# One product spreads all expert weights of a token group, and VectorE takes half of the first rounding

**Trace summary.** How to read it: one execution, slowest core, us unless ns; L and a number is a source line. 1 busy time by engine, 2 the same in 40 slices (tenths; PEclk the granted TensorE clock), 3 DMA queues, 4 the chain that set the end, 5 groups by cost and what they waited for, 6 DMA issues and landing times.

```text
span 86.1 us, 1302 instructions
## 1 busy us (share of the span) xinstructions
PE 81.3 (95%) x350; PEld 63.8 (74%) x350; DVE 65.6 (76%) x215; ACT 57.8 (67%) x129; POOL 43.6 (51%) x49
## 2 busy tenths in 40 slices
PE   5999999899999999999999999998999999999960
PEld 4747778576788888887888688885788888687950
DVE  0046799998999989997397897877897395983980
ACT  0568989997894686657998384789707874338600
POOL 7419795489792996659698769142540000000000
PEclk9999999999999999999999999999999999999999
DMA  0899950000000000000000000000000300200015
GB/s 19 199 343 399 403 210 0 0 0 4 0 0 8 4 0 0 0 0 0 0 0 0 0 0 8 0 4 0 0 0 0 122 0 0 92 30 0 8 61 183
DMA packets 2743, 4.51 MB, mean 52 GB/s; under 512 B 433, under 2 KB 1329, under 8 KB 2737
## 3 DMA queue, kind: packets, MB, share of 16 engines
q1 hardware_dynamic: 2160, 4.00, 12.8%
q10 hardware_dynamic: 576, 0.43, 1.7%
HBM read 3.38 MB, written 1.05 MB: 51 GB/s over the span
## 4 chain that ended last, share of the span: by engine, by line
PE 75%; DVE 8%; ACT 7%; DMA 5%; issue 2%; DVEq 0%
PE bank L930 12%; PE bank L932 11%; PE bank L931 11%; PE bank L1019 5%; PE bank L1014 5%; PE bank L1013 5%; DMA x_raw<-x_t 5%; PE bank L1056 5%; PE bank L1003 4%; PE bank L1067 3%; PE bank L1073 3%; PE bank L1068 3%; ACT own L344 2%; DVE gu L619 2%; ACT x_hi L319 1%
## 5 line engine op out<-in xcount | busy, mean ns | idle before, releaser
L237 POOL TENSOR_TENSOR h_lo<-h,h_hi 128x512 fp32r<-128x512 f32 x19 | 24.5, 1300 | 10.5 <-ACT h_hi L365 10.4
L930 PE MATMUL bank<-x_hi,win_hi 128*128 128x512 f32 x36 | 14.4, 401 | 0.3 <-DVE gu L619 0.3
L356 ACT ACTIVATE act_g<-bank 128x512 f32<-128x512 f32 x20 | 11.8, 597 | 3.7 <-PE bank L932 3.4
L931 PE MATMUL bank<-x_hi,win_lo 128*128 128x512 f32 x36 | 14.1, 392 | 0.0
L365 ACT ACTIVATE h_hi<-h 128x512 fp32r<-128x512 f32 x20 | 12.6, 630 | 2.3 <-DVE h L627 2.2
L932 PE MATMUL bank<-x_lo,win_hi 128*128 128x512 f32 x36 | 14.1, 391 | 0.0
L393 ACT ACTIVATE r_hi<-bank 128x512 fp32r<-128x512 f32 x16 | 9.2, 597 | 5.0 <-PE bank L1056 4.2
L636 DVE SCALAR_TENSOR_TENSOR r_lo<-bank,r_hi 128x512 fp32r<-128x512 f32 x16 | 10.7, 683 | 2.2 <-ACT r_hi L393 2.2
L627 DVE TENSOR_TENSOR h<-bank,gu 128x512 f32<-128x512 f32 x16 | 10.9, 683 | 0.9 <-PE bank L1003 0.9
L619 DVE TENSOR_TENSOR gu<-bank,act_g 128x512 f32<-128x512 f32 x16 | 10.8, 677 | 0.5 <-ACT act_g L356 0.5
L930 PEld LDWEIGHTS bank<-x_hi,win_hi 128*128 128x128 f32 x36 | 6.8, 188 | 3.2 <-issue 2.1
(11 more groups left out here) (122 smaller groups left out, 165.6 us busy)
## 6 DMA issues: line engine op xcount, KB each, us to landing
x_raw<-x_t SPq DMA_DIRECT2D x4, 256.0 KB, 6.6
sel_sb<-select SPq DMA_DIRECT2D x1, 768.0 KB, 7.2
out<-x_raw SPq DMA_DIRECT2D x3, 256.0 KB, 2.1
w_raw<-w_t SPq DMA_DIRECT2D x2, 256.0 KB, 7.9
win_raw<-w_in ACTq DMA_DIRECT2D x3, 128.0 KB, 4.5
wdn_raw<-w_down SPq DMA_DIRECT2D x1, 320.0 KB, 7.7
win_raw<-w_in SPq DMA_DIRECT2D x2, 128.0 KB, 4.2
out<-x_raw SPq DMA_DIRECT2D x2, 128.0 KB, 2.0
```

The source lines that it names most:

```text
L237: p.tensor_tensor(h_lo[g % 2][:, c, :], h[g % 2][:, c, :], h_hi[g % 2][:, c, :].bitcast(f32), ALU.subtract).then_inc(h_lo_ready, 1)
L356: a.activation(act_g[:, c, :], g_bank(g, c)[:, :], ACT.Prelu, alpha=LEAK).then_inc(gate_ready, 1)
L930: t_.matmul(dst, w_hi, m_hi, start=True, stop=False)
L931: t_.matmul(dst, w_lo, m_hi, start=False, stop=False)
```

**Starting point.**

| | before |
|---|---|
| median of three runs | 88.67 us |
| profiled execution, its own time | 88.1 us |
| span of that profile | 86.1 us |
| TensorE (PE) busy | 81.3 us, 95% |
| weight loads (PEld) busy | 63.8 us, 74% |
| VectorE (DVE) busy | 65.6 us, 76% |
| ScalarE (ACT) busy | 57.8 us, 67% |
| GpSimd (POOL) busy | 43.6 us, 51% |
| TensorE's granted clock | 9 tenths or more in all 40 slices |

**Reference program.**

```python
# mixture: x is [2048, 128]; E = 8 experts of width M = 64, top 2; a shared expert of width 128
logits = (x @ wt.T + repeat(g @ wg.T)) / 2
scores = softmax(logits); topk_w, topk_idx = top_k(scores, 2); topk_w /= topk_w.sum(-1)
gp = leaky(einsum('th,ehm->etm', x, w_gate)); up = einsum('th,ehm->etm', x, w_up)
y_all = einsum('etm,emh->eth', gp * up, w_down)
y = (y_all[topk_idx] * topk_w).sum(1) + leaky(x @ sw_gate) * (x @ sw_up) @ sw_down
# feed-forward: 16 blocks of 32 units, each token keeps 4 blocks
mask = top 4 of softmax(y @ w_router + b_router)
h = relu(einsum('nd,ebd->neb', y, w1b) + b1b)
out = x + einsum('neb,ebd,ne->nd', h, w2b, mask) + b2
```

**Patch.** The hidden columns of the experts are put in another order on the host: every one of chunks 1 to 4 holds 16 units of each of the 8 experts, and row p of a chunk belongs to expert p mod 8. The spread weights are then the same for all four chunks, and one product for each group makes them (`weights(g)`), where there were four (`weight(g, 1)` to `weight(g, 4)`). The new product of a group waits until all four `times_weight` of the group before have read the bank. `sel_w` is 128 columns wide instead of 512. VectorE rounds the second half of the first group of `x` and the first piece of `win`; ScalarE rounds the first half of that group and no longer that piece. The lists of calls of TensorE, VectorE and ScalarE are in another order throughout, GpSimd's in four places.

```diff
-SEL_W, SEL_P, LAST_B1, SEL_COLS = (sum((EC * 128, HID, HID)[:i]) for i in range(4))
+SEL_W, SEL_P, LAST_B1, SEL_COLS = (sum((128, HID, HID)[:i]) for i in range(4))
...
-        sel_w = sb("sel_w", [128, EC * 128], f32r)
+        sel_w = sb("sel_w", [128, 128], f32r)
...
             def x_high(g):
+                part = HALVES[0] if g == 0 else slice(0, TOKENS)
                 act.wait_ge(x_in[g], 16)
-                a.activation(group(x_hi, g), group(x_raw, g), ACT.Copy).then_inc(x_hi_ready, 1)
+                a.activation(group(x_hi, g)[:, part], group(x_raw, g)[:, part], ACT.Copy).then_inc(x_hi_ready, 1)
...
             loads()
             x_high(0)
-            win_high(0)
             win_high(1)
...
             def times_weight(g, c):
-                dve.wait_ge(wb_ready, EC * g + c)
+                dve.wait_ge(wb_ready, g + 1)
...
+            def win0_high():
+                dve.wait_ge(win_in[0], 16)
+                v.tensor_copy(piece(win_hi, 0), piece(win_raw, 0)).then_inc(win0_hi_ready, 1)
+
+            def x0_half():
+                dve.wait_ge(x_in[0], 16)
+                v.tensor_copy(group(x_hi, 0)[:, HALVES[1]], group(x_raw, 0)[:, HALVES[1]]).then_inc(x0_half_ready, 1)
...
             clear_warm()
+            x0_half()
+            win0_high()
+            x0_low()
+            win0_low()
             router1_high()
-            x0_low()
             router1_low()
...
-            def weight(g, c):
-                i = EC * g + c
-                if c == 1:
-                    pe.wait_ge(w_row_ready, g + 1)
-                if i == 1:
+            def weights(g):
+                pe.wait_ge(w_row_ready, g + 1)
+                if g:
+                    pe.wait_ge(h_done, EC * g)
+                else:
                     pe.wait_ge(sel_w_ready, 1)
                     pe.wait_ge(gate_ready, EC)
-                else:
-                    pe.wait_ge(h_done, i - 1)
-                t_.matmul(w_bank[:, :], sel_w[:, (c - 1) * 128:c * 128], group(w_row, g),
-                          start=True, stop=True).then_inc(wb_ready, 1)
+                t_.matmul(w_bank[:, :], sel_w[:, :], group(w_row, g), start=True, stop=True).then_inc(wb_ready, 1)
...
             run_idle(10)
-            conditions()
+            first_hi(0, 0)
             first_hi(0, 1)
-            first_hi(0, 0)
-            route_group(0)
             first_lo(0, 0)
-            give_condition()
             first_hi(1, 1)
             first_lo(0, 1)
+            conditions()
+            route_group(0)
...
-            weight(2, 2)
-            ffn_up(0, 1)
+            gate(3, 2)
+            up(3, 2)
             penalise(0, 1)
             router2(1)
-            up(3, 1)
-            gate(3, 2)
+            ffn_down(0, 0)
             ffn_up(0, 2)
-            weight(2, 3)
-            ffn_down(0, 0)
+            weights(3)
+            penalise(0, 2)
+            ffn_up(0, 3)
             down(2, 0)
-            ffn_up(0, 3)
-            weight(2, 4)
-            up(3, 2)
-            penalise(0, 2)
-            penalise(0, 3)
-            weight(3, 1)
             down(2, 1)
...
     def columns(w):
-        return arr(w).transpose(1, 0, 2).reshape(D, E * M)
+        return arr(w).reshape(E, D, EC, 128 // E).transpose(1, 2, 3, 0).reshape(D, E * M)
...
-    expert_of = np.tile(np.repeat(np.eye(E, dtype=np.float32), M, axis=1), (2, 1))
+    expert_of = np.tile(np.eye(E, dtype=np.float32), (2, 128 // E))
```

More of the change, by code:

```diff
@@ L147, in build @@
         win_hi_ready, win0_lo_ready, win_lo_ready = sem("win_hi_ready"), sem("win0_lo_ready"), sem("win_lo_ready")
+        win0_hi_ready, x0_half_ready = sem("win0_hi_ready"), sem("x0_half_ready")
         later_hi_ready, later_lo_ready = sem("later_hi_ready"), sem("later_lo_ready")
@@ L224, in win_low @@
             def win_low(c):
-                pool.wait_ge(win_hi_ready, c + 1)
+                pool.wait_ge(win_hi_ready, c)
                 p.tensor_tensor(piece(win_lo, c), piece(win_raw, c), piece(win_hi, c).bitcast(f32),
@@ L270, in blocks @@
                                 ALU.subtract).then_inc(sel_p_ready, 1)
+            pads()
             clear()
-            pads()
             win_low(1)
@@ L288, in _ @@
             h_low(0, 4)
+            later_low(1)
             spread_weights(1)
-            later_low(1)
             h_low(1, 0)
@@ L297, in _ @@
             blocks()
+            later_low(2)
             spread_weights(3)
-            later_low(2)
             h_low(2, 0)
@@ L412, in _ @@
             x_high(0)
-            win_high(0)
             win_high(1)
             win_high(2)
+            gates(0, 0)
             win_high(3)
+            x_high(1)
             own_logits1(0)
-            x_high(1)
-            gates(0, 0)
             gates(0, 1)
@@ L422, in _ @@
             x_high(2)
+            gates(0, 2)
             exp1(0)
-            gates(0, 2)
+            own_logits1(1)
+            gates(0, 3)
             x_high(3)
-            gates(0, 3)
             gates(0, 4)
-            experts()
-            own_logits1(1)
             own_logits1(2)
             gates(1, 0)
+            experts()
             later_high(0)
+            gates(1, 1)
+            h_high(0, 0)
             own_logits1(3)
-            h_high(0, 0)
-            gates(1, 1)
+            gates(1, 2)
             h_high(0, 1)
-            gates(1, 2)
             h_high(0, 2)
-            exp1(1)
             gates(1, 3)
             h_high(0, 3)
+            exp1(1)
+            later_high(1)
+            gates(1, 4)
             h_high(0, 4)
-            gates(1, 4)
-            later_high(1)
-            h_high(1, 0)
             gates(2, 0)
             y_high(0)
-            b1_high()
+            later_high(2)
             gates(2, 1)
+            h_high(1, 0)
             own_logits2(0)
@@ L452, in _ @@
             h_high(1, 1)
+            gates(2, 3)
             exp2(0)
-            gates(2, 3)
+            b1_high()
             h_high(1, 2)
+            gates(2, 4)
             h_high(1, 3)
-            gates(2, 4)
+            gates(3, 0)
             h_high(1, 4)
-            gates(3, 0)
             h_high(2, 0)
+            gates(3, 1)
             pen_rows(0)
+            h_high(2, 1)
             y_high(1)
-            later_high(2)
             relus(0, 0)
-            gates(3, 1)
-            h_high(2, 1)
-            own_logits2(1)
+            gates(3, 2)
             relus(0, 1)
             h_high(2, 2)
+            own_logits2(1)
+            relus(0, 2)
             h_high(2, 3)
+            h_high(2, 4)
             exp2(1)
-            relus(0, 2)
-            h_high(2, 4)
+            h_high(3, 0)
             relus(0, 3)
-            h_high(3, 0)
-            gates(3, 2)
             y_high(2)
+            h_high(3, 1)
             gates(3, 3)
-            h_high(3, 1)
+            h_high(3, 2)
             own_logits2(2)
+            gates(3, 4)
             pen_rows(1)
-            h_high(3, 2)
             exp2(2)
+            h_high(3, 3)
             relus(1, 0)
             relus(1, 1)
-            gates(3, 4)
-            h_high(3, 3)
+            h_high(3, 4)
             relus(1, 2)
-            h_high(3, 4)
-            pen_rows(2)
             relus(1, 3)
             y_high(3)
+            pen_rows(2)
+            own_logits2(3)
             relus(2, 0)
+            exp2(3)
             relus(2, 1)
-            own_logits2(3)
-            exp2(3)
             relus(2, 2)
@@ L723, in router2_low @@
                     .then_inc(rt_lo_ready, 1)
+            def win0_high():
[4 more added lines that the diff above has]
+                v.tensor_copy(group(x_hi, 0)[:, HALVES[1]], group(x_raw, 0)[:, HALVES[1]]).then_inc(x0_half_ready, 1)
             def x0_low():
                 dve.wait_ge(x_hi_ready, 1)
+                dve.wait_ge(x0_half_ready, 1)
                 v.tensor_tensor(group(x_lo, 0), group(x_raw, 0), group(x_hi, 0).bitcast(f32),
@@ L730, in win0_low @@
             def win0_low():
-                dve.wait_ge(win_hi_ready, 1)
+                dve.wait_ge(win0_hi_ready, 1)
                 v.tensor_tensor(piece(win_lo, 0), piece(win_raw, 0), piece(win_hi, 0).bitcast(f32),
@@ L752, in _ @@
             clear_warm()
+            x0_half()
+            win0_high()
+            x0_low()
+            win0_low()
             router1_high()
-            x0_low()
             router1_low()
-            router2_high()
-            win0_low()
             condition()
+            times_up(0, 0)
             turn_logits1(0)
-            router2_low()
-            ranks()
             route(0, 0)
-            times_up(0, 0)
             route(0, 1)
             route(0, 2)
+            ranks()
             times_up(0, 1)
@@ L768, in _ @@
             route(0, 4)
+            times_up(0, 2)
+            router2_high()
             route(0, 5)
@@ L773, in _ @@
             route(0, 9)
-            times_up(0, 2)
             route(0, 10)
```

(218 more changed lines are left out.)

**Predicted.** The prediction took TensorE's stream of matmuls, busy for 95% of the span, to bound the kernel. It summed 88.67 - 2.8 (12 products) - 0.1 (earlier start) = 85.8 us, with a range of 84.6 to 87.3 us.

**Effect.** Run time went down by 4.4%.

| | before | after |
|---|---|---|
| median | 89.37 us (4 runs, 88.00 to 90.88) | 84.46 us (4 runs, 84.31 to 84.65) |
| ratio of the times, 95% interval | | 0.956 (0.949 to 0.963) |
| profiled execution, its own time | 88.1 us | 84.65 us |
| its span | 86.1 us | 82.5 us |
| TensorE busy | 81.3 us, 95%, 350 matmuls | 77.7 us, 94%, 338 matmuls |

The kernel is faster by 4.4%. Two of the four runs before (90.07 and 90.88 us) were slow ones, and the ratio leaves them out: it goes by the other two, 88.00 and 88.67 us, so the gain is 3.9 us here and not the 4.9 us between the medians. Beside the experiments the kernel before was run again, with medians of 88.65 to 88.88 us, 4.2 to 4.4 us above 84.46 us. The profiled execution of before (88.1 us) lies at the low end of its runs, so the 3.6 us between the spans understate the gain.

A forecast was written before the change was run, and what follows sets the result against it.

The forecast's parts named there:

- TensorE's stream sets the time: Whole kernel: TensorE's matmuls, busy 95% of the span, bound it, so their count sets the time if other engines feed it.
- the reorderings: The other changes in call order: counted as nothing, as few TensorE waits were left to win and new ones may come.
- The 12 products: 12 of 16 spreading products leave TensorE's stream, with no idle time ahead of them, at 0.23 us each: 2.8 us less.
- The first rounding: At the start: VectorE's two pieces let the first product start 0.1 to 0.15 us sooner than 5.90 us; counted 0.1 us.
- The rival, TensorE running into the new wait on all four multiplications,: Single product waits 0.7 us ahead of three groups: 2.1 us return, 87.9 us; no own chance, within 2% 0.22.

The follow-up runs named there:

- the kernel before with the new start: The kernel before, with only the first rounding split between ScalarE and VectorE and TensorE's first eleven calls in the order of after: 89.69 us, ratio 1.009.

**Why the prediction was right in direction and short in size.**

The forecast was 85.8 us (84.6 to 87.3) and faster. The kernel took 84.46 us, ratio 0.956 (0.949 to 0.963). By the ratio that is 84.8 us from 88.67 us, inside the range; the measured median itself lies 0.1 us below it. That the kernel gets faster was right, and so was that TensorE's stream sets the time. Two terms of the sum were wrong in opposite ways, one too large and one put at nothing, and partly hid each other, so the nearness of 85.8 us is in part luck.

**The main cause is the new order of the calls.** With four spread products in a row for each group and the whole first rounding on ScalarE, so with as many matmuls as before, the lists of after gave 86.07 us against 88.76 us, ratio 0.970 (0.967 to 0.973): 2.7 us of the gain. With one spread product for each group and the same rounding, two kernels that differ in the order of the calls alone took 88.13 and 84.43 us, 3.7 us apart. The forecast counted the reorderings as nothing, because few waits of TensorE seemed left to win. That is the step that failed. The profile's list of waits showed 0.7 us, but the distances between starts of matmuls held 3.4 us beyond the 0.227 us that one costs in a full queue; the new order with as many matmuls left 1.1 us. Which of the many moved calls did it was not separated.

**The 12 products: mechanism right, size too large.** The forecast took 12 x 0.23 = 2.8 us off, as they stood in TensorE's stream with no idle time ahead, and let nothing of it come back. With order and rounding the same, 16 products took 86.07 us and 4 took 84.43 us: 1.6 us. In the old order they gave only 0.75 us (88.88 to 88.13 us, ratio 0.989, 0.980 to 0.998), and there the distances between starts held 1.9 us more from 12 us on (4.6 us against 2.7 us). Matmuls that leave the stream let TensorE reach the next result sooner than the other engines have it. In the new order one such return was found and tested. An addition of 128 x 12 elements in the routing on VectorE, to the small tile `den`, started just behind a subtraction of GpSimd and took 1.27 us instead of 0.16 us, and TensorE's router product and its next spread product each started 0.24 to 0.26 us late behind it. With its tile in PSUM it took 0.17 us and the kernel 84.01 us, 0.45 us less, of which up to 0.2 us may be a difference between the times at which the two were run. The kernels with 16 products in the new order did not have this collision (0.16 us), so 0.3 to 0.45 us of the 1.1 us that came back were a matter of the moment at which two engines met. The rest was not tested. The kernel before had shorter collisions of the same kind: the same operation took 0.75 and 0.79 us there.

**The first rounding: the start sooner, the end not.** The forecast counted 0.1 us. The first product started 0.44 us sooner (5.90 to 5.46 us), as VectorE's copies took 0.29 us and not the 0.41 us taken from a subtraction. The low part of x came sooner too (its subtraction began at 5.36 us instead of 5.61 us), where the forecast had it no sooner. But with the rounding put back on ScalarE the kernel took 84.43 us against 84.46 us, and with 16 products in the new order the time was the same with either rounding (86.07 and 86.08 us). In the profiled execution the low part of the first weights came late: its subtraction stood beside one of GpSimd's and took 0.96 us instead of 0.41 us, and TensorE waited for it until 6.98 us. That this is what ate the lead in every run is not shown. The term of 0.1 us was near the 0 us measured, but the start and the wait behind it were both wrong.

**The rival, TensorE running into the new wait on all four multiplications,** did not come about: in neither order does a profile list a wait of a single spread product for VectorE. The spread product of a group was held once, for 0.5 us by the profile's list, and then for GpSimd's operation that makes the rows of weights. Its other half, TensorE catching up with the engines that feed it, is what happened in the old order, to 2 of the 2.7 us. It was not VectorE alone: the longest wait there, 0.8 us, was for ScalarE's penalty rows.

The kernel before differs more from run to run (88.0 to 90.9 us) than the kernels in the new order (84.1 to 84.7 us for the two with 4 products and `den` in SBUF). Why its usual run lies 0.7 us above its profiled one stays open; putting the one product that needs the small load (`small_sb`, with the condition and the router weights) behind TensorE's first two products of x left the median where it was (88.98 against 88.76 us, ratio 0.999 to 1.006).

**What to carry to other kernels.**

Where one engine is 95% busy, measure its holes by the distances between starts, not by the list of waits: here 3.4 us stood behind a list of 0.7 us, and an order that closed them was worth more than the work removed. Price removed work with its return: in a stream fed by engines that are 76% and 67% busy, 2.7 us of matmuls gave 0.75 us without a new order and 1.6 us with one. After such a change look for small operations that suddenly last several times as long, as the 0.16 us that became 1.27 us here: two engines may be meeting at SBUF, and moving one tile may cure it, as it did here.

**What the runs showed of the hardware.**

A short VectorE operation on SBUF can last as long as the GpSimd operation beside it. The addition to `den`, 128 x 12 elements, took 1.27 us from 26.40 us, and ended 0.04 us behind a GpSimd subtraction of 1.28 us begun at 26.35 us; with `den` in PSUM it took 0.17 us beside the same subtraction. Only the place of the tile differed, so it was the operation's access to SBUF that was held. The page "SBUF — State Buffer" of the Trainium skill, section "Who interferes with whom", says that VectorE's `tensor_scalar` can, where its operands allow it, run in a mode that takes a port pair shared with GpSimd, that whichever of the two issues first keeps the pair for its whole instruction, and that the other one blocks. The two traces agree: behind GpSimd's subtraction the operation was held with its tile in SBUF, and was not with its tile in PSUM.

TensorE's granted clock can fall to its lower level early in this kernel. In the kernel with one product in the old order the profiled execution had waits of 0.92 us (for the small load, until 5.91 us) and 0.54 us (for the router weights, until 7.41 us). From 7.4 to 10.8 us most of its matmuls started 0.43 us apart, where it is 0.227 us at the full clock of 2.4 GHz, and its page has

```profile
PEclk9997599999999999999999999999999999999999
```

where the fifth slice is at 5 tenths, the lower level of 1.2 GHz; the execution took 89.45 us where the median was 88.13 us. That the two waits are the cause is not shown: in the kernel before with the new start TensorE waited 1.19 us until 11.57 us, and its clock stayed full. The page "TensorE: Matmul & The Clock Gate" of the Trainium skill, Part 1, says that the clock is gated by how busy the engine has been recently; the fall behind two waits agrees with it in kind, and the full clock behind the single wait of 1.19 us shows that one such wait need not bring it. The four runs of the kernel before at 90.07 to 90.87 us beside the experiments have a mean granted clock of 0.981, the execution of 89.45 us has 0.980, and all other runs there have 0.994 or more. Where in those four the clock fell was not seen in a trace.
